# One expert's two batches as a row of 1280 slots in pieces of 512, 512 and 256 columns

## The chip, the cores and the metric

The kernel runs on one core of one Trainium2 chip. The metric is the device time of one execution in microseconds. A core has a matrix engine (TensorE, PE in the profile, with weight loads listed as PEld), a vector engine (VectorE, DVE), an activation engine (ScalarE, ACT), GpSimd (POOL) and a queue engine (SyncE, SP); DMA queues are fed by SP, ACT and POOL. PSUM, to which TensorE writes, has eight banks of 512 fp32 columns on each of 128 partitions.

## The reference, cut to what matters

An attention layer with a delta rule over 2 x 2048 tokens of width 128 comes first, with a residual and a layer norm; the change does not touch it. Then a mixture of 8 experts, in which each token goes to its two best experts, with room for 640 tokens for each expert and each of the two batches (`capacity = 2048*2/8*1.25`):

```python
h1 = jnp.einsum('ebcm,emh->ebch', dispatch, w1)      # 128 -> 448
h3 = jnp.einsum('ebcm,emh->ebch', dispatch, w3)      # 128 -> 448
expert_out = jnp.einsum('ebch,ehm->ebcm', jax.nn.silu(h1) * h3, w2)   # 448 -> 128
final = jnp.einsum('ebcm,bsec->bsm', expert_out, combine_mask)
x = _layernorm(x + final)
```

## The kernel before, in words

Up to about 320 us the kernel does the attention, the first norm, the choice of experts, and scatters each token with its row number and its gate weight into `slots_in`, a DRAM table of 2 x 8 x 640 slots. The expert phase follows, and after it the last norm, which reads the summed rows back (`rows_l`), normalises them on DVE and ACT and stores them.

The expert phase works in 16 **units**, one for each expert e and batch `par`, numbered n = 2e + par. A unit is 640 slots, that is five tiles of 128 (CT = 5). All five engines have a list of their own for it, written out by hand, and meet by semaphores:

- **PE** (`unit`, L974): `hidden` makes the 7 chunks of 128 hidden rows (w1 has three and a half, w3 as many; the two halves share one chunk). It runs them over 320 columns (HALF) twice. Each fill of a bank is three matmuls in fp32r, high and low parts of weights and slots (L953), and the fills go round the five banks HB = 1 to 5. Then `flip` transposes the five tiles of the next unit (L912), and `down` multiplies each tile with w2 in plain fp32: 4 chunks a tile, two matmul instructions each in the profile, so 8 a tile and 40 a unit (L968). Results of tiles 0 to 2 go to bank 6, of tiles 3 and 4 to half of bank 7; the other half of bank 7 and bank 0 take the transposes.
- **ACT** (`unit`, L1215): `gate` takes silu of a w1 chunk out of PSUM (L1204), eight a unit; `w_high` rounds half of the next expert's weights (L1117); `turn` copies the transposes (L1198); `y_out` scales the five result tiles by the gate weights into `ye` (L1212). y_out of a unit comes before the gates of the next one.
- **DVE** (`unit`, L1566): `rows` works out the target rows of the unit (L1549 to L1556) and waits until older results of that batch have landed; `gated` multiplies silu by the w3 chunk out of PSUM into `hb` (L1539); `w_low` and `x_low` make the low parts (L1476, L1563).
- **POOL** (`send_back`, L1698): one indirect DMA for each result tile adds its rows into `x1_store` (L1705); 80 in all.
- **SP**: `load_slots` (L578) brings the next units' slots, `load_weights` (L543) the next expert's w13 and w2. At the end `rows_l` of batch 0 is read when all of batch 0's sums have landed, then batch 1's (L603).

A bank is given back by its last reader: a w1 chunk by ACT's silu, a w3 chunk and the shared one by DVE's product (waits at L947 to L952).

Of the kernel before, what the change touches and what calls it, by code (L numbers as in the profile page):

```python
# [29 lines left out]
HALF = CAP // 2  # L30
# [109 lines left out]
HB = (1, 2, 3, 4, 5)  # L140
XB, YB, REST = 0, 6, 7

YT = 3


def chunks_of(s):

    i, g = s % 4 - 1, s // 4
    return (i, FC + 1 + i, g) if i >= 0 else (FC, None, g)


def fill_of(s):

    i, g = s % 4 - 1, s // 4
    return HID * g + (1 + 2 * i if i >= 0 else 0)


def filled_by(fill):

    i, g = fill % HID, fill // HID  # L160
    return 4 * g + (i + 1) // 2, i % 2 == 1


def flipped(k):

    return (XB, slice(0, YT * P), slice(0, YT * P)) if k == 0 else (REST, slice(256, 512), slice(YT * P, CAP))


def build(nc, x, xT, WkT, WqT, Wvb, Wg, Wo, norm_w, gateT, w13_in, w2, out):
# [14 lines left out]
    with ctx:  # L184
# [120 lines left out]
        hs = sb("hs", [P, 4, HALF])  # L305
# [9 lines left out]
        hb = sb("hb", [P, 2, FC + 1, CAP])  # L315
# [6 lines left out]
        row = sb("row", [P, 2, CT], U32)  # L322
        gs = sb("gs", [P, 2, CT])
# [141 lines left out]
        def result_at(i):  # L465
            return ps[:, YB, P * i:P * i + P] if i < YT else ps[:, REST, P * (i - YT):P * (i - YT) + P]

# [7 lines left out]
        def _(sp):  # L475
# [67 lines left out]
            def load_weights(e, we):  # L543
# [3 lines left out]
                wait(sp, y_mm, 4 * (e - 1))  # L547
# [9 lines left out]
            for p in range(NP + LAST):  # L557
# [14 lines left out]
                if p == NP + 1:  # L572
                    load_weights(0, 0)
                    load_weights(1, 1)
# [18 lines left out]
            with sp.Fori(0, E // 2 - 1) as i:  # L593
                for we in (1, 0):
                    e = 2 * i + 2 - we
                    load_slots(2 * e + 2, 0)
                    load_weights(e + 1, 1 - we)
                    load_slots(2 * e + 3, 1)

# [12 lines left out]
        def _(pe):  # L612
# [308 lines left out]
            def flip(n, par):  # L921
# [3 lines left out]
                wait(pe, ye_ready, CT * (n - 1))  # L925
# [4 lines left out]
            def hidden(n, e, we, par, first=False):  # L930
                pe.wait_ge(wl_ready, 2 * e + 2)
                if not first:
                    pe.wait_ge(xl_ready, 2 * n + 2)
                wh = w13h[:, we].rearrange("p k f -> p (k f)")
                wl = w13l[:, we].rearrange("p k f -> p (k f)")
                for s in range(8):
                    c1, c3, g = chunks_of(s)
                    cols = slice(HALF * g, HALF * g + HALF)
                    if first and s % 4 == 0:

                        pe.wait_ge(xl_ready, 1 + g)
                    for k, c in enumerate((c1, c3)):
# [4 lines left out]
                        old, m = (fill - 5, n) if fill >= 5 else (10 + fill if fill < 4 else 9, n - 1)  # L947
                        group, first = filled_by(old)
                        if first:
                            wait(pe, hs_ready, 8 * m + group + 1)  # L950
                        else:
                            wait(pe, h_ready, 8 * m + group + 1)  # L952
                        for t, (w_, x_) in enumerate(((wh, xeTh), (wh, xeTl), (wl, xeTh))):  # L953
                            last = mm(ps[:, HB[fill % 5], 0:HALF], w_[:, P * c:P * c + P], x_[:, par, cols],  # L954
# [3 lines left out]
            def down(n, e, we, par, ahead=True):  # L958
                pe.wait_ge(h_ready, 8 * n + 4)
                pe.wait_ge(w2_ld[we], 2 * (8 * e + 16 - 8 * we))  # L960
                wait(pe, ye_ready, CT * n)
                for i in range(CT):
                    if i == HALF // P:
                        pe.wait_ge(h_ready, 8 * n + 8)
                    if i == YT and ahead:
                        pe.wait_ge(xl_ready, 2 * n + 3)
                    for c in range(FC + 1):
                        last = mm(result_at(i), hb[:, par, c, P * i:P * i + P], w2s[:, we, c, :],  # L968
                                  start=(c == 0), stop=(c == FC))
                    if i in (YT - 1, CT - 1):  # L970
                        last.then_inc(y_mm, 1)

            pe.wait_ge(slot_ready, NP)
            def unit(e, we, par, ahead=True, first=False):  # L974
                n = 2 * e + par
                hidden(n, e, we, par, first)
                if ahead:
                    flip(n + 1, 1 - par)
                down(n, e, we, par, ahead)

            flip_first()
            for e in range(2):
                for par in range(2):
                    unit(e, e, par, first=(e, par) == (0, 0))
            with pe.Fori(1, E // 2 - 1) as i:
                for we in range(2):
                    for par in range(2):
                        unit(2 * i + we, we, par)
            for e in range(E - 2, E):
                for par in range(2):  # L990
                    unit(e, e % 2, par, ahead=(e, par) != (E - 1, 1))

        @block.scalar
        def _(act):
# [118 lines left out]
            def w_high(e, we, k):  # L1113

                act.wait_ge(ew_ld[we], 8 * e + 16 - 8 * we)
                wait(act, h_mm, 16 * (e - 1))
# [76 lines left out]
            def turn(n, par):  # L1193
                act.wait_ge(xeT_mm, n + 1)
                wait(act, h_mm, 8 * (n - 1))
# [4 lines left out]
            def gate(n, s):  # L1200
                act.wait_ge(h_mm, 8 * n + s + 1)
                wait(act, h_ready, 8 * n + s - 3)
                src, to = (slice(0, P), slice(0, P)) if s % 4 else (slice(0, FT), slice(FT, P))
                af(hs[to, s % 4, :], ps[src, HB[fill_of(s) % 5], 0:HALF], ACT.Silu).then_inc(hs_ready, 1)  # L1204

            def y_out(n, par):
                wait(act, y_back[par], CT * (8 * n - 8 * par))
                act.wait_ge(row_ready, n + 1)
                for i in range(CT):
                    if i in (0, YT):  # L1210
                        act.wait_ge(y_mm, 2 * n + 1 + i // YT)
                    af(ye[:, par, i, :], result_at(i), ACT.Identity,  # L1212
                       scale=gs[:, par, i:i + 1]).then_inc(ye_ready, 1)

            def unit(e, we, par, ahead=True):  # L1215
                n = 2 * e + par
                for s in range(8):
                    gate(n, s)
                    if ahead and s == 5:
                        w_high(e + 1, 1 - we, par)  # L1220
                if ahead or par == 0:
                    turn(n + 1, 1 - par)
                y_out(n, par)

            turn_first()
            for e in range(2):
                for par in range(2):
                    unit(e, e, par)
            with act.Fori(1, E // 2 - 1) as i:
                for we in range(2):  # L1230
                    for par in range(2):
                        unit(2 * i + we, we, par)
            for e in range(E - 2, E):
                for par in range(2):
                    unit(e, e % 2, par, ahead=e < E - 1)
# [19 lines left out]
        def _(dve):  # L1255
# [216 lines left out]
            def w_low(e, we, k):  # L1472

                dve.wait_ge(wh_ready, 2 * e + k + 1)
                wait(dve, h_mm, 16 * (e - 1))
# [56 lines left out]
            def gated(n, par, s):  # L1532
                dve.wait_ge(hs_ready, 8 * n + s + 1)
                if s == 0:
                    wait(dve, y_mm, 2 * (n - 1))
                c, c3, g = chunks_of(s)
                rows_ = slice(0, P) if c3 else slice(FT, P)
                at = HB[(fill_of(s) + (1 if c3 else 0)) % 5]
                v.tensor_tensor(hb[rows_, par, c, HALF * g:HALF * g + HALF], ps[rows_, at, 0:HALF], hs[rows_, s % 4, :],  # L1539
                                ALU.mult).then_inc(h_ready, 1)  # L1540

            def rows(n, par, first=False):

                if first:
# [9 lines left out]
                wait(dve, y_back[par], CT * (8 * n - 8 * par))  # L1554
                v.tensor_copy(gs[:, par, :], xe[:, par, :, D + 1])
                v.tensor_copy(row[:, par, :], row_f[:]).then_inc(row_ready, 1)  # L1556
# [9 lines left out]
            def unit(e, we, par, ahead=True, clear=False, first=False):  # L1566
                n = 2 * e + par
                rows(n, par, first)
                for s in range(8):
                    gated(n, par, s)  # L1570
                    if clear and s == 1:

                        v.memset(hb[0:FT, par, FC, :], 0.0)
# [166 lines left out]
```

## Time and profile before

| | |
|---|---|
| runs, us | 533.47, 534.72, 725.83 (median 534.72) |
| profiled execution, us | 530.58, of which span 528.8 |
| mean granted TensorE clock | 0.964 |
| busy in the span | PE 91%, PEld 76%, DVE 63%, ACT 62%, POOL 61% |
| expert phase, by the chain of waits | first hidden matmul 321.32, last result matmul ends 502.46 |

The profile is one execution; its own time is 4.1 us under the median of the runs. Busy shares are means over all stages, and the expert phase is read from views of its own stretch. Busy time of PE is modelled from pipelined matmuls, so the spacing of starts says more than the duration of one.

### The profile page before, as it was taken

The page shows a single profiled execution, that of the slowest core. Times are in us where ns is not written, and L with a number is a line of the kernel's source. Part 1 is how long each engine was busy: PE and PEld are TensorE (multiplying, and loading weights), DVE is VectorE, ACT ScalarE, POOL GpSimd, SP SyncE. Part 2 cuts the span into 40 slices and gives each one's busy share as a digit, 9 for nine tenths or more (in the row PEclk, how much of TensorE's full clock was granted, in tenths as well). Part 3 has the DMA queues.
Part 4 walks back from the last instruction along what each step waited for, and adds up shares of the span by engine and source line. Part 5 has one row for each costly group of instructions (what it writes and reads, how often), then busy time and mean ns, then how long its engine had stood idle before and what let it go on. Part 6 is the DMA issues. An engine that isn't in the chain of part 4 may idle for free.

```text
span 528.8 us, 18873 instructions
## 1 busy us (share of the span) xinstructions
PE 479.4 (91%) x7053; PEld 402.9 (76%) x7053; DVE 331.0 (63%) x1315; ACT 328.4 (62%) x915; POOL 320.9 (61%) x441
## 2 busy tenths in 40 slices
PE   6989999999999999999989887999999999999900
PEld 4666766767777777777766587999999999999900
DVE  4536657867688686877967954654555545555344
ACT  3636767677777877777746624555555455555466
POOL 3053628757678676786874570556777667767650
PEclk9999999999999999999989997999999999999955
DMA  3358873672555645547274232354654536543366
GB/s 95 32 88 225 264 122 41 101 98 30 69 48 69 83 45 71 53 53 95 33 161 59 34 46 82 47 107 58 129 108 58 110 50 131 103 59 34 31 141 203
DMA packets 154164, 45.83 MB, mean 87 GB/s; under 512 B 107040, under 2 KB 148640, under 8 KB 154080
## 3 DMA queue, kind: packets, MB, share of 16 engines
q1 hardware_dynamic: 132208, 29.60, 28.8%
q0 software_dynamic: 20288, 9.51, 19.2%
q10 hardware_dynamic: 1584, 5.59, 2.8%
q8 instruction: 54, 0.88, 0.7%
q14 instruction: 30, 0.25, 0.1%
HBM read 21.13 MB, written 23.55 MB: 84 GB/s over the span
## 4 chain that ended last, share of the span: by engine, by line
PE 69%; DMA 8%; POOL 8%; issue 5%; ACT 4%; DVE 3%; SPq 2%; POOLq 1%; ACTq 0%; DVEq 0%
PE ps L954 19%; PE ps L968 14%; PE ps L692 4%; PE ps L677 3%; POOL slots_in L1664 3%; PE ps L649 3%; PE ps L652 2%; POOL xs L1647 2%; PE ps L912 2%; POOL prod L1646 2%; PE ps L716 2%; PE ps L844 2%; DMA a_diag<-hb 2%; PE ps L706 1%; PE ps L818 1%
## 5 line engine op out<-in xcount | busy, mean ns | idle before, releaser
L1705 POOL DMA_INDIRECT x_store<-xk,row x80 | 123.5, 1544 | 69.6 <-ACT xk L1212 47.0
L1664 POOL DMA_INDIRECT slots_in<-x,slot x64 | 99.7, 1557 | 25.4 <-issue 17.1
L1539 DVE TENSOR_TENSOR hb<-ps,hs 128x320 f32<-128x320 f32 (+1 forms) x128 | 62.9, 491 | 55.5 <-ACT hs L1204 54.9
L1204 ACT ACTIVATE hs<-ps 128x320 f32<-128x320 f32 (+1 forms) x128 | 55.8, 436 | 36.3 <-PE ps L954 35.5
L968 PE MATMUL ps<-w2s,hb 128*128 128x128 f32 x640 | 74.1, 275 | 0.0
L968 PEld LDWEIGHTS ps<-w2s,hb 128*128 128x128 f32 x640 | 72.8, 192 | 0.0
L954 PE MATMUL ps<-xeTh,w13h 128*128 128x320 f32 x224 | 71.6, 320 | 1.0 <-DVE xeTl L1563 1.0
L954 PE MATMUL ps<-xeTh,w13l 128*128 128x320 f32 x224 | 70.2, 313 | 0.0
L954 PE MATMUL ps<-xeTl,w13h 128*128 128x320 f32 x224 | 70.2, 313 | 0.0
L1212 ACT ACTIVATE xk<-ps,gs 128x128 f32<-128x128 f32 x80 | 24.2, 365 | 45.4 <-PE ps L968 45.4
L1646 POOL TENSOR_TENSOR prod<-a,xs 128x28 f32<-128x28 f32 (+11 forms) x120 | 33.4, 278 | 25.1 <-DVE xs L1374 16.3
L954 PEld LDWEIGHTS ps<-xeTh,w13h 128*128 128x128 f32 x224 | 43.2, 193 | 1.3 <-issue 1.3
L954 PEld LDWEIGHTS ps<-xeTl,w13h 128*128 128x128 f32 x224 | 43.1, 193 | 0.0
L954 PEld LDWEIGHTS ps<-xeTh,w13l 128*128 128x128 f32 x224 | 43.1, 192 | 0.0
L1678 POOL TENSOR_TENSOR Vk<-V,sq 128x256 f32<-128x256 f32 x16 | 10.6, 660 | 51.7 <-ACT sq L1045 51.7
L1647 POOL TENSOR_TENSOR xs<-xs,prod 128x28 f32<-128x28 f32 (+11 forms) x120 | 33.9, 282 | 9.4
L1062 ACT ACTIVATE TT<-x32T 32x256 f32<-32x256 f32 x64 | 26.5, 414 | 16.6 <-DVE x L1316 16.0
L677 PE MATMUL ps<-y,xTs 128*128 128x512 f32 x64 | 32.7, 601 | 1.4 <-ACT y L1006 0.9
L692 PE MATMUL ps<-gq,xTs 128*128 128x512 f32 x64 | 33.8, 610 | 0.0
L652 PE MATMUL ps<-xeTh,w13h 128*128 128x256 f32 x99 | 33.1, 335 | 0.0
L653 PE MATMUL ps<-xeTl,w13h 128*128 128x256 f32 x99 | 27.9, 281 | 0.0
L654 PE MATMUL ps<-xeTh,w13l 128*128 128x256 f32 x99 | 27.8, 280 | 0.0
(206 smaller groups left out, 1067.6 us busy)
## 6 DMA issues: line engine op xcount, KB each, us to landing
slots_in<-zeros ACTq DMA_DIRECT2D x10, 520.0 KB, 4.8
xe<-slots_in SPq DMA_DIRECT2D x15, 325.0 KB, 3.0
w<-w_in SPq DMA_DIRECT2D x8, 448.0 KB, 4.0
xTs<-xT SPq DMA_DIRECT2D x4, 512.0 KB, 4.8
a_diag<-hb SPq DMA_DIRECT2D x64, 32.0 KB
inv<-xs SPq DMA_DIRECT2D x16, 128.0 KB
xi<-inv SPq DMA_DIRECT2D x16, 128.0 KB, 3.4
xk<-x SPq DMA_DIRECT2D x8, 256.0 KB, 4.0
```

The costliest lines, as they stand in the source:

```text
L652: mm(to, hi, xhs[:, r], start=True, stop=False)
L653: mm(to, hi, xls[:, r], start=False, stop=False)
L677: mm(ps[:, to, :], xTs[:, b, cols(n)], y[:, n % YR, b].rearrange("p h t -> p (h t)"), start=True, stop=True).then_inc(fill_mm, 1)
L692: mm(ps[:, to, :], xTs[:, b, cols(n)], gq[:, n % 2, b].rearrange("p h t -> p (h t)"), start=True, stop=True).then_inc(fill_mm, 1)
L954: last = mm(ps[:, HB[fill % 5], 0:HALF], w_[:, P * c:P * c + P], x_[:, par, cols], start=(t == 0), stop=(t == 2))
L968: last = mm(result_at(i), hb[:, par, c, P * i:P * i + P], w2s[:, we, c, :], start=(c == 0), stop=(c == FC))
L1204: af(hs[to, s % 4, :], ps[src, HB[fill_of(s) % 5], 0:HALF], ACT.Silu).then_inc(hs_ready, 1)
L1539: v.tensor_tensor(hb[rows_, par, c, HALF * g:HALF * g + HALF], ps[rows_, at, 0:HALF], hs[rows_, s % 4, :], ALU.mult).then_inc(h_ready, 1)
L1646: link(g.tensor_tensor(pr_, bc(a16[r, j + 1:, j], 2, j + 1), bc(xs[r, 0, j, 0:j + 1], 1, m), ALU.mult))
L1647: link(g.tensor_tensor(xs[r, 0, j + 1:, 0:j + 1], xs[r, 0, j + 1:, 0:j + 1], pr_, ALU.subtract))
L1664: g.indirect_dma_start(out=xs_d[:, :], out_offset=bass.IndirectOffsetOnAxis(ap=to, axis=0), in_=x1[:, p % 2, j, k, :], in_offset=None, com ...
L1705: g.indirect_dma_start(out=x1_d[:, :], in_=ye[:, par, i, :], in_offset=None, out_offset=bass.IndirectOffsetOnAxis(ap=row[:, par, i:i + 1], ...
```

## The change: what it does

An expert is now one row of ten tiles, both batches side by side, cut into pieces a, b and c of 4, 4 and 2 tiles (512, 512 and 256 columns). Expert 0 has four pieces of 3, 2, 3 and 2 tiles. `hidden(piece)` runs the seven chunks once over the piece's columns. The fills go round four banks, HB = 2 to 5; banks 0 and 1 take the transposes, and a piece's results go half to bank 6 and half to bank 7. `hb` holds two pieces of 512 columns.

The order on PE for an expert is: hidden(a), down(c of the expert before), hidden(b), flip of the next expert's batch 0, down(a), hidden(c), flip of its batch 1, down(b). ACT and DVE follow the same order; y_out goes by pieces and halves. `row` and `gs` get four buffers instead of two, so that `rows` waits for the landings of two experts before, and POOL's loop runs over two experts. SP's order becomes w13, slots of batch 0, slots of batch 1, w2; w2 waits for the last down of the expert two before.

```diff
-HB = (1, 2, 3, 4, 5)
-XB, YB, REST = 0, 6, 7
+HB = (2, 3, 4, 5)
+XB, YB = (0, 1), (6, 7)
+WIDE = 4 * P
+def pieces(first):
+    return ((0, 3), (3, 5), (5, 8), (8, 10)) if first else ((0, 4), (4, 8), (8, 10))
...
-        hs = sb("hs", [P, 4, HALF])
+        hs = sb("hs", [P, 4, WIDE])
-        hb = sb("hb", [P, 2, FC + 1, CAP])
+        hb = sb("hb", [P, 2, FC + 1, WIDE])
...
+            def hidden(piece):
+                pe.wait_ge(wl_ready, 2 * piece.e + 2)
...
+                n = P * piece.tiles
+                for s in range(4):
+                    for k, c in enumerate(chunks_of(s)):
+                        if c is None:
+                            continue
+                        fill = fill_of(s) + k
+                        if fill >= 4:
+                            base, (group, alone) = piece.groups, filled_by(fill - 4)
+                        else:
+                            base, (group, alone) = piece.groups - 4, filled_by(fill + 4 if fill < 3 else 3)
+                        wait(pe, hs_ready if alone else h_ready, base + group + 1)
+                        for t, (w_, x_) in enumerate(((wh, xh_), (wh, xl_), (wl, xh_))):
+                            last = mm(ps[:, HB[fill % 4], 0:n], w_[:, P * c:P * c + P], x_,
+                                      start=(t == 0), stop=(t == 2))
+                    last.then_inc(h_mm, 1)
+            def down(piece):
+                pe.wait_ge(h_ready, piece.groups + 4)
+                pe.wait_ge(w2_ld[piece.we], 2 * (8 * piece.e + 16 - 8 * piece.we))
+                for k in range(2):
+                    if not piece.very_first:
+                        wait(pe, ye_ready, 2 * CT * piece.e + piece.start - (0 if k else piece.late))
+                    for t in piece.halves[k]:
+                        i = t - piece.start
+                        for c in range(FC + 1):
+                            last = mm(result_at(piece, k, t), hb[:, piece.turn, c, P * i:P * i + P],
+                                      w2s[:, piece.we, c, :], start=(c == 0), stop=(c == FC))
+                    last.then_inc(y_mm, 1)
+            def first_expert():
+                a, b, c, d = (Piece(0, 0, j) for j in range(4))
+                flip_first()
+                hidden(a)
+                hidden(b)
+                down(a)
+                flip(1, 1)
+                down(b)
+                hidden(c)
+                flip(2, 0)
+                hidden(d)
+                flip(3, 1)
+                down(c)
+            def expert(e, we, ahead=True):
+                a, b, c = (Piece(e, we, j) for j in range(3))
+                hidden(a)
+                down(Piece(e - 1, 1 - we, -1))
+                hidden(b)
+                if ahead:
+                    flip(2 * e + 2, 0)
+                down(a)
+                hidden(c)
+                if ahead:
+                    flip(2 * e + 3, 1)
+                down(b)
...
+            def gates(piece, weights=None):
+                for s in range(4):
+                    gate(piece, s)
+                    if weights and s == 1:
+                        w_high(*weights)
+            def y_out(piece):
+                e, we = piece.e, piece.we
+                for k in range(2):
+                    act.wait_ge(y_mm, 2 * piece.ahead + k + 1)
+                    for t in piece.halves[k]:
+                        par, i = divmod(t, CT)
+                        if i == 0 or t == piece.start:
+                            wait(act, y_back[par], 16 * CT * e)
+                            act.wait_ge(row_ready, 2 * e + par + 1)
+                        af(ye[:, par, i, :], result_at(piece, k, t), ACT.Identity,
+                           scale=gs[:, 2 * we + par, i:i + 1]).then_inc(ye_ready, 1)
+            def expert(e, we, ahead=True):
+                a, b, c = (Piece(e, we, j) for j in range(3))
+                gates(a, (e + 1, 1 - we, 0) if ahead else None)
+                y_out(Piece(e - 1, 1 - we, -1))
+                gates(b, (e + 1, 1 - we, 1) if ahead else None)
+                if ahead:
+                    turn(2 * e + 2, 0, c.groups)
+                y_out(a)
+                gates(c)
+                if ahead:
+                    turn(2 * e + 3, 1, c.groups + 4)
+                y_out(b)
...
             def rows(e, we, par, first=False):
-                wait(dve, y_back[par], CT * (8 * n - 8 * par))
+                if not (isinstance(e, int) and e < 2):
+                    dve.wait_ge(y_back[par], 16 * CT * (e - 1))
...
+            def expert(e, we, ahead=True):          # DVE
+                rows(e, we, 0)
+                gated(a, (e + 1, 1 - we, 0) if ahead else None)
+                rows(e, we, 1)
+                gated(b, (e + 1, 1 - we, 1) if ahead else None)
+                if ahead:
+                    x_low(2 * e + 2, 0)
+                gated(c)
+                if ahead:
+                    x_low(2 * e + 3, 1)
```

## Rows read from the trace of the kernel before

**Rows 1.** Busy time by stretch: engines with (instructions), granted clock, DMA share, GB/s.
```profile
341.80:364.16 22.36, 22.36 (x177) 22.35 (x176) 12.29 (x34) 12.41 (x33) 15.28 (x11) 1.00 0.52 92
```
**Rows 2.** The chain of waits, one period of the units: start, length, what.
```profile
386.76 4.47 PE ps L968 x40
391.23 6.17 PE ps L954 x42
397.94 4.47 PE ps L968 x40
```
**Rows 3.** Instructions in order of time: 320-column hidden matmuls of unit 6.
```profile
391.36 0.31 PE L954 MATMUL ps<-xeTh,w13l 128*128 128x320 f32 x1
...
392.97 0.31 PE L954 MATMUL ps<-xeTl,w13h 128*128 128x320 f32 x1
```
**Rows 4.** The same view, 256-column fp32r matmuls of the attention stage.
```profile
285.93 0.28 PE L653 MATMUL ps<-xeTl,w13h 128*128 128x256 f32 x1
...
286.76 0.28 PE L654 MATMUL ps<-xeTh,w13l 128*128 128x256 f32 x1
```
**Rows 5.** The lower clock: busy time by stretch, then its matmuls in order.
```profile
323.50:326.50 3.00, 3.00 (x13) 3.00 (x12) 1.42 (x3) 0.87 (x2) 0.00 (x0) 0.50 0.32 105
...
323.59 0.47 PE L954 MATMUL ps<-xeTh,w13l 128*128 128x320 f32 x1
...
324.65 0.47 PE L954 MATMUL ps<-xeTh,w13h 128*128 128x320 f32 x1
```
**Rows 6.** In order of time: the turn from unit 5's results to unit 6's gates.
```profile
390.98 0.39 PE L954 MATMUL ps<-xeTh,w13h 128*128 128x320 f32 x1
...
391.26 0.63 ACT L1212 ACTIVATE xk<-ps,gs 128x128 f32<-128x128 f32 x2 [0.90 <-PE ps L968]
...
391.92 0.43 ACT L1204 ACTIVATE hs<-ps 64x320 f32<-64x320 f32 x1
...
392.48 0.49 DVE L1539 TENSOR_TENSOR hb<-ps,hs 64x320 f32<-64x320 f32 x1 [1.32 <-ACT hs L1204]
```
**Rows 7.** Groups by line and shape, DVE and ACT, 330 to 502.5 us.
```profile
L1563 DVE TENSOR_TENSOR xeTl<-ps,xeTh 128x384 fp32r<-128x384 f32 x15 | 8.4, 558 | 0.0
L1563 DVE TENSOR_TENSOR xeTl<-ps,xeTh 128x256 fp32r<-128x256 f32 x15 | 6.4, 425 | 0.0
L1555 DVE COPY gs<-xe 128x5 f32<-128x5 f32 x15 | 2.6, 171 | 23.1 <-DMA x_store<-xk,row 23.1
...
L1198 ACT ACTIVATE xeTh<-ps 128x384 fp32r<-128x384 f32 x15 | 7.3, 485 | 0.0
L1198 ACT ACTIVATE xeTh<-ps 128x256 fp32r<-128x256 f32 x15 | 5.8, 384 | 1.6
```
**Rows 8.** Page, part 6, DMA issues: count, KB each, median us to landing.
```profile
xe<-slots_in SPq DMA_DIRECT2D x15, 325.0 KB, 3.0
w<-w_in SPq DMA_DIRECT2D x8, 448.0 KB, 4.0
```
**Rows 9.** The end in order of time: POOL's last tiles and ACT's results.
```profile
498.75 1.54 POOL L1705 DMA_INDIRECT x_store<-xk,row  x1 [0.30 <-issue]
501.89 1.54 POOL L1705 DMA_INDIRECT x_store<-xk,row  x1 [1.59 <-ACT xk L1212]
...
507.42 1.54 POOL L1705 DMA_INDIRECT x_store<-xk,row  x1 [0.30 <-issue]
509.27 1.54 POOL L1705 DMA_INDIRECT x_store<-xk,row  x1 [0.30 <-issue]
...
500.78 0.88 ACT L1212 ACTIVATE xk<-ps,gs 128x128 f32<-128x128 f32 x3 [2.32 <-PE ps L968]
```
**Rows 10.** The chain of waits at the end.
```profile
497.98 4.48 PE ps L968 x40
...
509.27 3.27 DMA x_store<-xk,row
...
512.55 2.88 DMA xTs<-x_store
```

More of the change, by code:

```diff
@@ L928, in flip @@
                 last.then_inc(xeT_mm, 1)
[L930 to L942, printed above, removed]
+            def hidden(piece):
+                pe.wait_ge(wl_ready, 2 * piece.e + 2)
+                if piece.very_first:
+                    pe.wait_ge(xl_ready, 1)
+                elif piece.end <= CT:
+                    pe.wait_ge(xl_ready, 4 * piece.e + 2)
+                else:
+                    pe.wait_ge(xl_ready, 4 * piece.e + 4)
+                wh = w13h[:, piece.we].rearrange("p k f -> p (k f)")
+                wl = w13l[:, piece.we].rearrange("p k f -> p (k f)")
+                xh_, xl_ = (x_[:].rearrange("p a c -> p (a c)")[:, piece.cols] for x_ in (xeTh, xeTl))
+                n = P * piece.tiles
+                for s in range(4):
+                    for k, c in enumerate(chunks_of(s)):
                         if c is None:
@@ L985, in _ @@
+            pe.wait_ge(slot_ready, NP)
+            first_expert()
+            expert(1, 1)
             with pe.Fori(1, E // 2 - 1) as i:
                 for we in range(2):
[L987 to L991, printed above, removed]
+                    expert(2 * i + we, we)
+            expert(E - 2, 0)
+            expert(E - 1, 1, ahead=False)
@@ L1115, in w_high @@
                 act.wait_ge(ew_ld[we], 8 * e + 16 - 8 * we)
-                wait(act, h_mm, 16 * (e - 1))
+                if not (isinstance(e, int) and e < 2):
+                    act.wait_ge(h_mm, 12 * (e - 1) + 4)
                 af(w13h[:, we, k, :], w13[:, we, k, :], ACT.Copy).then_inc(wh_ready, 1)
@@ L1215, in unit, with gate @@
[L1215 to L1228, printed above, removed]
+            def gate(piece, s):
+                act.wait_ge(h_mm, piece.groups + s + 1)
+                wait(act, h_ready, piece.groups + s - 3)
+                src, to = (slice(0, P), slice(0, P)) if s else (slice(0, FT), slice(FT, P))
+                n = P * piece.tiles
+                af(hs[to, s, 0:n], ps[src, HB[fill_of(s) % 4], 0:n], ACT.Silu).then_inc(hs_ready, 1)
@@ new lines, in first_expert @@
+            def first_expert():
+                a, b, c, d = (Piece(0, 0, j) for j in range(4))
+                turn_first()
+                gates(a)
+                gates(b, (1, 1, 0))
+                y_out(a)
+                turn(1, 1, 0)
+                y_out(b)
+                gates(c, (1, 1, 1))
+                turn(2, 0, 8)
+                gates(d)
+                turn(3, 1, 16)
+                y_out(c)
+            def expert(e, we, ahead=True):
[5 more added lines that the diff above has]
+                    turn(2 * e + 2, 0, c.groups)
+                y_out(a)
+                gates(c)
+                if ahead:
+                    turn(2 * e + 3, 1, c.groups + 4)
+                y_out(b)
@@ L1229, in _ @@
+            first_expert()
+            expert(1, 1)
             with act.Fori(1, E // 2 - 1) as i:
                 for we in range(2):
[L1231 to L1235, printed above, removed]
+                    expert(2 * i + we, we)
+            expert(E - 2, 0)
+            expert(E - 1, 1, ahead=False)
+            y_out(Piece(E - 1, 1, -1))
@@ L1530, in _, with gated, rows @@
                 at(place, p - 6)
[L1532 to L1542, printed above, removed]
+            def gated(piece, weights=None):
+                if not piece.no_older:
+                    dve.wait_ge(y_mm, 2 * (piece.ahead - 1))
+                n = P * piece.tiles
+                for s in range(4):
+                    dve.wait_ge(hs_ready, piece.groups + s + 1)
+                    c, c3 = chunks_of(s)
+                    rows_ = slice(0, P) if s else slice(FT, P)
+                    at = HB[(fill_of(s) + (1 if s else 0)) % 4]
+                    v.tensor_tensor(hb[rows_, piece.turn, c, 0:n], ps[rows_, at, 0:n], hs[rows_, s, 0:n],
+                                    ALU.mult).then_inc(h_ready, 1)
+                    if piece.no_older and s == 1:
+                        v.memset(hb[0:FT, piece.turn, FC, :], 0.0)
+                    if weights and s == 1:
+                        w_low(*weights)
+            def rows(e, we, par, first=False):
+                n = 2 * e + par
                 if first:
@@ L1564, in x_low, with first_expert @@
                                     ALU.subtract).then_inc(xl_ready, 1)
[L1566 to L1573, printed above, removed]
-                    if ahead and s == 5:
-                        w_low(e + 1, 1 - we, par)
-                if ahead or par == 0:
-                    x_low(n + 1, 1 - par)
-            x_low(0, 0, (0, 1))
-            for e in range(2):
-                for par in range(2):
-                    unit(e, e, par, clear=e == 0, first=(e, par) == (0, 0))
+            def first_expert():
+                a, b, c, d = (Piece(0, 0, j) for j in range(4))
+                x_low(0, 0, (0, 1))
+                rows(0, 0, 0, first=True)
+                gated(a)
+                gated(b, (1, 1, 0))
+                x_low(1, 1)
+                rows(0, 0, 1)
+                gated(c, (1, 1, 1))
+                x_low(2, 0)
+                gated(d)
+                x_low(3, 1)
+            def expert(e, we, ahead=True):
+                a, b, c = (Piece(e, we, j) for j in range(3))
+                rows(e, we, 0)
[7 more added lines that the diff above has]
+                    x_low(2 * e + 3, 1)
+            first_expert()
+            expert(1, 1)
             with dve.Fori(1, E // 2 - 1) as i:
@@ L1585, in _ @@
                 for we in range(2):
-                    for par in range(2):
-                        unit(2 * i + we, we, par)
+                    expert(2 * i + we, we)
             link.leave(E // 2 - 2)
-            for e in range(E - 2, E):
-                for par in range(2):
-                    unit(e, e % 2, par, ahead=e < E - 1)
+            expert(E - 2, 0)
+            expert(E - 1, 1, ahead=False)
             def offset(g):
```

128 lines of the change are left out of this document (52 added, 76 removed).

## The prediction

> **What bounds the kernel now.** I read the chain of waits first, then busy time by stretch, then the instructions in order of time. From the first hidden matmul to the last result matmul the chain runs through PE alone. A unit is 42 hidden matmuls in 6.17 us, five transposes and 40 result matmuls in 4.47 us, and the next unit's hidden matmuls follow at once [rows 2]. From the start of one down to the next is 11.18 us, of which 0.54 is the transposes. Two units are 22.36 us, and in such a stretch PE is busy for 22.36 us at granted clock 1.00; ACT and DVE are busy for 12.4 and 12.3, POOL for 15.3 [rows 1]. So there is no PE gap that a later placing of the results could close. In this phase the change can win only if the same products cost PE less in wider matmuls, and it loses wherever PE now has to wait. After PE's end comes a tail of POOL, landing, load and norm [rows 9, 10].
>
> **The change part by part.**
>
> *Width of the hidden matmuls.* At 320 columns twelve starts lie between 391.36 and 392.97, eleven steps in 1.61: 0.1467 us each (42 of them make 6.17 [rows 2, 3]). At 2.4 GHz one column a cycle would be 0.1333, so 0.0134 is extra. The 256-column matmuls of the same type lie seven steps in 0.83 apart, 0.1186 [rows 4]; a column a cycle is 0.1067, extra 0.0119. At granted clock 0.50, that is 1.2 GHz, four steps take 1.06: 0.265 for 320 columns, no extra [rows 5]. The open price is that of 512 columns, which no row shows. Upper end: the extra grows with the columns, 1.6 x 0.1467 = 0.2347. Lower end: no extra, 0.2133. A fixed extra of 0.013 gives 0.2263, a line through both widths gives 0.2310; I take their middle, 0.2285, since both ends of that line are rows of the same kind of matmul. Seven experts have two pieces of 512 and one of 256: 42 x 0.2285 + 21 x 0.1186 = 9.60 + 2.49 = 12.09 against 84 x 0.1467 = 12.32: minus 0.23 an expert, minus 1.6 in all (ends minus 6.1 and plus 0.2). Expert 0 has 384 and 256: by the line 42 x 0.1748 + 42 x 0.1186 = 12.32, nothing. Down and flip keep their number and width.
>
> The Trainium skill, TensorE: Matmul & The Clock Gate, section Back-to-back issue gap, gives N / 2.4 + 2.5 ns as the warm gap between matmuls taken by themselves, 0.2158 us at 512 columns; by that, as an estimate, the seven experts would win 5.4 us. The same formula gives 0.1358 at 320, where the trace has 0.1467 [rows 3], so here the trace does not agree at the width that it shows.
>
> *Four banks instead of five, and the short piece.* Fill 4 of a piece reuses the bank of fill 0, so it waits for the silu and the product of group 0; before, with five banks, fill 5 did. Take piece c, which starts right behind down(a), as unit 6 starts behind unit 5's down. There hidden starts at 390.98, ACT scales the last two result tiles from 391.26 to 391.89, starts the silu at 391.92 for 0.43, and DVE's product starts at 392.48 for 0.49 [rows 6]. ACT is thus free 0.91 after hidden's start. For 256 columns I scale by the copies: 485 to 384 ns over 128 columns on ACT, 558 to 425 on DVE, so 0.79 and 1.04 ns a column [rows 7]; silu 0.38, product 0.42. The bank comes back at 0.91 + 0.03 + 0.38 + 0.08 + 0.42 and about 0.1 for the release: 1.92. Fill 4 is due after 12 matmuls, 12 x 0.1186 plus 0.08 that the first one takes longer: 1.50. So PE waits 0.4 in piece c, a wait that did not exist: with 320 columns and five banks the bank came back at about 2.1 and was due at 0.08 + 15 x 0.1467 = 2.28. If ACT were free at once, the first fill's end (0.44, and 0.2 of drain) would give 1.65 and a wait of 0.15; if the later groups slip too, I allow 0.7. Seven times: plus 2.8 (1.0 to 4.9). In a wide piece the same chain is 0.77 + 0.2 + 0.58 + 0.08 + 0.69 + 0.1 = 2.42 against 12 x 0.2285 + 0.08 = 2.82: 0.4 to spare, nothing. Queued behind the waiting matmul are only the rest of hidden(c) and flip; ACT and DVE have the slack of rows 1.
>
> *Expert 0, piece d.* Flip stands right in front of hidden(d), with no down between. ACT has the last silu of c, then the two turn copies, before d's first silu; DVE has x_low before d's first product. With the last silu to 0.2 + 0.48, the two copies to about 1.6 and the second x_low to 2.2 after hidden(c)'s end, the product ends near 2.7; fill 4 is due at 0.55 + 1.50 = 2.05. Plus 0.7, between 0 and 1.
>
> *The tail.* POOL starts a tile every 1.85 us (507.42 to 509.27) and its first tile 1.1 us after ACT starts scaling (500.78 to 501.89) [rows 9]. Before, five tiles were left: POOL started at 501.89, 0.57 ahead of PE's end at 502.46, and its last tile started 6.81 after that end [rows 9, 10]. Now, counted back from PE's end T: down(c) 1.79, down(b) 3.57, hidden(c) 2.89 with its wait, so down(a) ends at T - 8.25 and its first half at T - 10.04; POOL starts at T - 8.9 and has all ten tiles of the last expert ahead: last start T - 8.9 + 9 x 1.85 = T + 7.7. No tile on the way comes late (the last one is ready at about T + 1). Plus 0.9 (0 to 1.9, if a tile more is left over). Batch 0's last tile is the fifth, at T - 1.5 instead of 498.75, that is T - 3.7; its norm has 1.5 us before batch 1's rows come, as those move by 0.9 too, so it adds nothing.
>
> *What lies beside PE.* SP: slots of the next batch 0 are asked for after `rows`, during down(b), and land in about 3.0 [rows 8], over 8 us before their flip; those of batch 1 after gated(a), 8 us before theirs. w13 takes 4.0 and is needed 15 us later; w2, now last in SP's queue, waits for down(c) of the expert two before and is needed most of an expert later. DVE's `rows` waited 23.1 us for landings [rows 7]; with four buffers that goes, but PE idled for none of it, and the next thing late is silu. POOL needs 18.5 of some 22.4 us an expert, so its queue drains; ACT's wait for batch 1's landings comes 10 us after them. A second down half waits for results scaled one piece before, done in all but the last down(c), where it is within 0.1. If POOL's cover went, each tile would cost its 1.85.
>
> **Sum:** -1.6 + 2.8 + 0.7 + 0.9 = +2.8. The profiled execution took 530.58, so 533.4 on its footing. The two near runs, 533.47 and 534.72, stand 2.9 and 4.1 over the profile and the median of the runs shown is the latter; on their middle, 534.1, I get **536.9**.
>
> **The rivals.**
> 1. *Wide matmuls shed the extra.* The extra belongs to something that fp32 matmuls show less of: 40 take 4.47 [rows 2], 0.1118 for 256 cycles, 0.005 extra. Then 512 costs 0.2183, an expert 11.66, minus 4.6 in all, and with the waits and tail 533.9; with the smallest waits (1.0 and 0) 531.4. Against it stand both fp32r widths. The Trainium skill's formula named above is of this kind. Chance 0.15.
> 2. *The extra is a share of the columns.* 0.0134 of 0.1333 is 10.1%, 0.0119 of 0.1067 is 11.2%: the rows bear this nearly as well. 512 costs 0.2347, the wide pieces win nothing, and 538.7 comes out. Chance 0.18.
> 3. *Slower: the four banks bind in every piece.* Place: fill 4 of each piece. It decides from the point where silu and product on 512 columns, with their release, take over 0.4 longer than I scaled from 256 and 384. Half a microsecond past it costs 0.5 in each wide piece and 0.9 in c, 1.9 an expert, 13.3 over seven; with -1.6, 0.7 and 0.9, about 547. For it: no row has 512 columns, and ACT's free time is late by y_out. Against: both engines are at 55% [rows 1]. Chance 0.08.
>
> **How the numbers follow.** The forecast (532.8 to 541.0 with all its unknowns at one end) has 0.55, and 0.04 is for something not in these rows. 2% is 10.7 us, about what a measurement of this kernel tells from no change. Forecast and rivals 1 and 2 lie inside it; rival 3 lies outside; even 512 columns without extra save only 6.1. Faster 0.03, within 0.88, slower 0.09. The range goes from rival 1 with small waits, less the spread of the runs, to the forecast's own upper end, which takes in rival 2: 530.5 to 541.0.
>
> **What would show it.** Starts of the 512-column matmuls 0.226 to 0.231 apart (0.218: rival 1; 0.235: rival 2); PE idle some 0.4 before fill 4 of each c, ended by DVE's product, and none in a and b (there: rival 3); POOL's last tile 7.7 after PE's end. It is wrong if PE waits for something I gave cover: slots, landings, or result banks.

## The result and the profile after

The changed kernel takes **541.22 us** in the median of ten runs, the kernel before 533.82; the ratio is **1.0144, interval 1.0098 to 1.019**. The ratio is that of the fast runs, without 613.5 and 546.04 of the changed kernel and 725.83 and 538.24 of the kernel before, which the medians hold. The changed kernel is slower, by 5.2 to 10.1 us, which is less than 2%. The forecast was 536.9 in a range of 530.5 to 541.0: the direction came as forecast, the loss is more than twice the forecast one, and the time lies just outside the range. A later set of runs of the same kernel (e9) gave 1.010, interval 1.0013 to 1.0188.

The profiled execution took 540.97 with a span of 539.2. First the chain of waits over one expert (start, length, what), which answers to [rows 2]:

```profile
374.89 4.90 PE ps L986 x21
379.79 1.78 PE ps L1000 x16
381.58 4.92 PE ps L986 x21
...
392.20 1.34 PE ps L986 x9
...
397.66 0.46 PE ps L986 x2
```

From one hidden(a) to the next, 374.89 to 397.66, are 22.77 us; two units took 22.36. The 42 wide matmuls take 4.90 + 4.92. Of piece c's 21 matmuls the chain holds only nine, from 392.20: it comes to PE there from another engine. Busy time by stretch, the line that answers to [rows 1], and the end behind the last result matmul:

```profile
374.65:397.42 22.77, 22.62 (x157) 20.44 (x155) 11.79 (x30) 12.00 (x28) 15.38 (x10) 1.00 0.53 90
512.35:539.20 26.85, 0.00 (x0) 0.00 (x0) 11.57 (x80) 16.68 (x50) 7.71 (x5) 0.57 0.69 171
```

PE is no longer busy all the time (22.62 of 22.77), at the same granted clock of 1.00. The spacing of the wide matmuls, in order of time, beside the 0.1467 of [rows 3]:

```profile
374.97 0.40 PE L986 MATMUL ps<-xeTl,w13h 128*128 128x512 f32 x1
...
375.90 0.39 PE L986 MATMUL ps<-xeTh,w13l 128*128 128x512 f32 x1
```

From the first of these to the fifth, four steps, are 0.93: 0.233 each, against the 0.2285 of the forecast. And piece c of one expert on three engines, the place that answers to [rows 6]:

```profile
390.66 0.63 ACT L1273 ACTIVATE xk<-ps,gs 128x128 f32<-128x128 f32 x2 [1.00 <-PE ps L1000]
...
391.31 0.89 ACT L1256 ACTIVATE hs<-ps 64x256 f32<-64x256 f32 x2
...
391.66 0.19 PEld L986 LDWEIGHTS ps<-xeTh,w13l 128*128 128x128 f32 x1
391.72 0.93 DVE L1618 TENSOR_TENSOR hb<-ps,hs 64x256 f32<-64x256 f32 x2 [3.06 <-ACT hs L1256]
391.77 0.28 PE L986 MATMUL ps<-xeTh,w13l 128*128 128x256 f32 x1
...
392.20 0.19 PEld L986 LDWEIGHTS ps<-xeTh,w13h 128*128 128x128 f32 x1 [0.36 <-DVE hb L1618]
392.20 0.39 PE L986 MATMUL ps<-xeTh,w13h 128*128 128x256 f32 x1
...
392.43 0.28 PE L986 MATMUL ps<-xeTl,w13h 128*128 128x256 f32 x1
```

The twelfth matmul starts at 391.77, the next at 392.20 instead of 391.89: 0.31 of waiting for the bank, and the step after it is 0.23 instead of 0.12, another 0.10. The weight loads (PEld) show what that 0.10 goes with: the load for the matmul at 391.77 started 0.11 ahead of it, the one for the matmul at 392.20 only together with it. Between them the chain is the forecast one: ACT finishes the results at 391.29, then the silu, then the product, the first of whose two instructions ends at 392.15.

The expert phase, first hidden to last result matmul, was 181.14 (321.32 to 502.46) and is 185.66 (326.69 to 512.35): plus 4.5. The tail was 26.34 and is 26.85: plus 0.5. The rest of this execution's difference, 5.4, lies ahead of the experts in code that the change does not touch; as an estimate, half of it and more is TensorE's lower clock (granted 0.50 from 38.4 to 48.6).

### The profile page after: what moved, and what is told of

Read it like the earlier page. It is cut to its first block, busy times and chain, and to the rows that moved or that the text cites. A ratio compares the mean times of both kernels' runs of the same rounds, so it can differ in the third digit from the quotient of the medians.

```text
span 539.2 us, 18464 instructions
## 1 busy us (share of the span) xinstructions
PE 486.4 (90%) x6906; PEld 391.8 (73%) x6906; DVE 326.0 (60%) x1287; ACT 326.0 (60%) x887; POOL 321.7 (60%) x441
## 4 chain that ended last, share of the span: by engine, by line
PE 67%; DMA 8%; POOL 8%; issue 6%; ACT 5%; DVE 4%; SPq 2%; POOLq 0%; ACTq 0%; DVEq 0%
PE ps L986 17%; PE ps L1000 13%; PE ps L724 4%; PE ps L709 3%; POOL slots_in L1757 3%; PE ps L681 3%; PE ps L684 2%; POOL xs L1740 2%; POOL prod L1739 2%; PE ps L748 2%; DMA inv<-xs 2%; PE ps L944 2%; PE ps L758 1%; PE ps L703 1%; PE ps L850 1%
## 5 line engine op out<-in xcount | busy, mean ns | idle before, releaser
L1798 POOL DMA_INDIRECT x_store<-xk,row x80 | 124.9, 1561 | 73.6 <-ACT xk L1273 47.7
L1618 DVE TENSOR_TENSOR hb<-ps,hs 64x512 f32<-64x512 f32 (+5 forms) x100 | 58.5, 585 | 82.7 <-ACT hs L1256 82.1
L1256 ACT ACTIVATE hs<-ps 64x512 f32<-64x512 f32 (+5 forms) x100 | 51.1, 511 | 47.6 <-PE ps L986 26.5
L986 PE MATMUL ps<-xeTh,w13h 128*128 128x512 f32 (+2 forms) x175 | 65.7, 375 | 2.5 <-DVE hb L1618 1.1
L986 PE MATMUL ps<-xeTl,w13h 128*128 128x512 f32 (+2 forms) x175 | 62.3, 356 | 0.0
L986 PE MATMUL ps<-xeTh,w13l 128*128 128x512 f32 (+2 forms) x175 | 61.9, 354 | 0.0
L1273 ACT ACTIVATE xk<-ps,gs 128x128 f32<-128x128 f32 x80 | 26.2, 365 | 41.0 <-PE ps L1000 40.8
L986 PEld LDWEIGHTS ps<-xeTh,w13h 128*128 128x128 f32 x175 | 33.8, 193 | 9.2 <-DVE hb L1618 3.4
L986 PEld LDWEIGHTS ps<-xeTh,w13l 128*128 128x128 f32 x175 | 33.6, 192 | 4.5
L986 PEld LDWEIGHTS ps<-xeTl,w13h 128*128 128x128 f32 x175 | 33.9, 194 | 3.7
```

The lines of the kernel that those rows point to most:

```text
L986: last = mm(ps[:, HB[fill % 4], 0:n], w_[:, P * c:P * c + P], x_, start=(t == 0), stop=(t == 2))
L1256: af(hs[to, s, 0:n], ps[src, HB[fill_of(s) % 4], 0:n], ACT.Silu).then_inc(hs_ready, 1)
L1618: v.tensor_tensor(hb[rows_, piece.turn, c, 0:n], ps[rows_, at, 0:n], hs[rows_, s, 0:n], ALU.mult).then_inc(h_ready, 1)
L1798: g.indirect_dma_start(out=x1_d[:, :], in_=ye[:, par, i, :], in_offset=None, out_offset=bass.IndirectOffsetOnAxis(ap=row[:, 2 * we + par, ...
```

## The experiments

Theory A: the expert phase loses because wide matmuls win nothing (the extra time is a share of the columns) and because PE waits where a short piece meets four banks. Rivals: the order of pieces makes the waits, not the banks (B); the attention stage is slower through moved buffers (C); the extra is fixed, and 512 has a price of its own (D); PE's clock in the attention stage falls more often than before (E).

### e1: the kernel before with four banks

```diff
-HB = (1, 2, 3, 4, 5)
+HB = (1, 2, 3, 4)
...
-old, m = (fill - 5, n) if fill >= 5 else (10 + fill if fill < 4 else 9, n - 1)
+old, m = (fill - 4, n) if fill >= 4 else (12 + fill if fill < 2 else 8 + fill, n - 1)
```

> The kernel before, with its fills going round four banks instead of five, nothing else. Theory A (the changed kernel loses in the expert phase: wide matmuls win nothing because the extra time is a share of the columns, 0.233 us at 512, and PE waits for a bank wherever a short piece meets four banks): the first reused bank is due 0.08 + 12 x 0.147 = 1.84 after a unit's start and comes back at about 2.1, so PE waits some 0.26 in each unit, 16 times, 4 us, ratio 1.008, and no wait elsewhere in the unit. Rival B (the number of banks does not matter, the new order of pieces does): no wait, ratio 1.000.

Ratio 1.010, interval 1.0064 to 1.0136. The chain of waits:

```profile
394.71 1.77 PE ps L954 x12
396.50 4.76 PE ps L954 x30
...
406.28 1.77 PE ps L954 x12
```

A unit takes 11.57 here (394.71 to 406.28) instead of 11.18, and hidden is cut after twelve matmuls, at fill 4. The number of banks alone costs the old order 0.39 in this unit. It is made otherwise than expected: 0.18 of waiting at fill 4 instead of 0.26, 0.10 more in the step behind it, as in piece c, and 0.08 in the step behind the first matmul of fill 8, where no loss was expected. B falls as the whole reason.

### e2: the kernel before with moved buffers

```diff
         hs = sb("hs", [P, 4, HALF])
+        moved = sb("moved", [P, 4, 4 * P - HALF])
```

> The kernel before, with an unused tile of 192 x 4 columns behind hs, so that hb and the tiles behind it lie where the changed kernel's hb begins. Rival C (part of the loss lies in the attention stage, whose buffers lie elsewhere in memory: the first hidden matmul came at 326.7 in the changed kernel's profile, 321.3 before): ratio 1.004 to 1.010, first hidden matmul near 326. Theory A: the later start is a matter of the one execution (TensorE at the lower clock from 38 to 49 us): ratio 1.000, and the unit takes 11.18 as before.

Ratio 0.9992, interval 0.9957 to 1.0027; first hidden matmul at 323.17, a unit 11.18. C falls, as far as it rests on where hb begins; the tiles behind hb lie elsewhere than in the changed kernel, whose hb is smaller.

### e3: five banks in the changed kernel

```diff
-HB = (2, 3, 4, 5)
-XB, YB = (0, 1), (6, 7)
+HB = (1, 2, 3, 4, 5)
+XB, YB = (0, 7), (6, 7)
...
-                down(a)
-                flip(1, 1)
+                flip(1, 1, 0)
+                down(a, 1)
...
+                    if k and turned is not None:
+                        pe.wait_ge(xl_ready, 2 * turned + 1)
```

> The changed kernel with five banks for the fills: bank 1 goes to them, and the second part of the transposes shares bank 7 with the second half of the results again, with the waits that this needs; in expert 0 the flip stands before down(a). Theory A: piece c's wait of 0.4 shrinks to 0.1, expert 0's waits in b and d (0.5 and 0.8) shrink to 0.1 and 0.3, so an expert takes 22.4 instead of 22.77 and the whole is some 3.2 us under the changed kernel, ratio to before about 1.008; 512 columns still take 0.233. Rival B: the waits come from the order (results before the gates on ACT), banks do not help: 22.77 and 1.014.

Ratio 1.0084, interval 1.0044 to 1.0123. The chain of waits:

```profile
394.35 4.91 PE ps L987 x21
...
410.06 2.56 PE ps L987 x21
...
416.74 0.47 PE ps L987 x2
```

Piece c now runs through, 21 matmuls in 2.56, and an expert takes 22.39 (394.35 to 416.74). That is all that widening wins once no bank is waited for: two units took 22.36. The 0.4 of the changed kernel's expert was the wait, and width wins nothing. The ratio does not come down to 1: expert 0 and the tail are left. In expert 0 the expectation missed. Its pieces b and d shrink, but PE now waits 0.67 ahead of b, whose fill 0 takes the bank of a's fill 5 and so waits for a's last silu:

```profile
330.24 0.49 ACT L1259 ACTIVATE hs<-ps 128x384 f32<-128x384 f32 x1 [0.56 <-PE ps L987]
...
330.87 0.36 PE L987 MATMUL ps<-xeTh,w13h 128*128 128x256 f32 x1 [0.67 <-ACT hs L1259]
```

### e4: pieces of 512, 384 and 384

```diff
-    return ((0, 3), (3, 5), (5, 8), (8, 10)) if first else ((0, 4), (4, 8), (8, 10))
+    return ((0, 3), (3, 5), (5, 8), (8, 10)) if first else ((0, 4), (4, 7), (7, 10))
```

> The changed kernel with experts 1 to 7 cut into 512, 384 and 384 columns instead of 512, 512 and 256; expert 0 as it was. Theory A: 384 columns take 0.175, hidden sums to 21 x (0.233 + 2 x 0.175) = 12.25, and the short piece's wait goes, as fill 4 is due at 2.18 and the bank comes back at about 2.16: an expert takes 22.3 instead of 22.77, ratio about 1.008. Rival B (what is lost is lost at the meeting of results and gates, whatever the width): the wait stays at about 0.4, 22.7, ratio 1.013.

Ratio 1.0025, interval 0.9993 to 1.0057. The chain of waits:

```profile
374.27 4.90 PE ps L986 x21
...
396.60 0.47 PE ps L986 x2
```

Only the cut changed, with four banks as they were, and the wait is gone: 22.33 an expert (374.27 to 396.60). In experts 1 to 7 the short piece and the four banks make the wait together; taking away either is enough. The ratio came lower than the 1.008 expected: besides the experts the tail is no longer than before (POOL's last tile starts 6.7 after PE's end; 6.81 before), so that expert 0 is left.

### e5: the widths by themselves

```diff
+            for n in (512, 448, 384, 320, 256, 192, 128):
+                for r in range(5):
+                    for t, (w_, x_) in enumerate(((wh, xh_), (wh, xl_), (wl, xh_))):
+                        mm(ps[:, HB[r], 0:n], w_[:, P * r:P * r + P], x_[:, 0:n], start=(t == 0), stop=(t == 2))
...
+            for r in range(12):
+                mm(ps[:, HB[r % 5], 0:512], wh[:, P * (r % 5):P * (r % 5) + P], xh_[:, 256:768], start=True, stop=True)
```

> The kernel before with, on PE alone behind its last result matmul, the hidden matmuls again over 512, 448, 384, 320, 256, 192 and 128 columns, fifteen of each width in the same round of three operands, and then 24 over 512 columns each of which is a product of its own in the next bank (twelve with one weight block, twelve with five). The results are not used. Theory A (the extra time is a share of the columns): 0.233 at 512, 0.205 at 448, 0.176 at 384, 0.147 at 320, 0.118 at 256, 0.088 at 192. Rival D (a fixed extra for each matmul of 0.013, and 512 costs more for a reason of its own, a whole bank): 0.233, 0.200, 0.173, 0.147, 0.119, 0.093. If the extra at 512 comes from adding into one bank, the 24 single products take less than 0.233; otherwise as much.

One profiled execution, at granted clock 1.00 in this stretch. The first matmul of each width (of 512 the second), in order of time, and the last group of single products:

```profile
505.13 0.41 PE L999 MATMUL ps<-xeTl,w13h 128*128 128x512 f32 x1
...
508.41 0.37 PE L999 MATMUL ps<-xeTh,w13h 128*128 128x448 f32 x1
...
511.49 0.34 PE L999 MATMUL ps<-xeTh,w13h 128*128 128x384 f32 x1
...
514.13 0.31 PE L999 MATMUL ps<-xeTh,w13h 128*128 128x320 f32 x1
...
516.34 0.28 PE L999 MATMUL ps<-xeTh,w13h 128*128 128x256 f32 x1
...
518.13 0.25 PE L999 MATMUL ps<-xeTh,w13h 128*128 128x192 f32 x1
518.22 0.28 PE L999 MATMUL ps<-xeTl,w13h 128*128 128x192 f32 x1
...
519.78 0.25 PE L999 MATMUL ps<-xeTh,w13h 128*128 128x128 f32 x1
...
524.29 2.96 PE L1003 MATMUL ps<-xeTh,w13h 128*128 128x512 f32 x12
```

Fifteen steps of 448, 384, 320 and 256 columns take 3.08, 2.64, 2.21 and 1.79: 0.205, 0.176, 0.147 and 0.119 each; fourteen of 512 take 3.28, 0.234. From 320 up that is 0.458 to 0.460 ns a column: a share, as theory A says; a fixed extra would make 448 columns 0.200. Single products over 512 columns take as much (2.96 less the last one's 0.39, over eleven steps, 0.234), so it is not the adding into one bank; and 448 columns, less than a bank, cost as much a column as 512. At 192 columns the step is 0.111 (1.56 over fourteen steps), no longer a matter of columns; neither A nor D had that.

### e6 and e8: more dummy matmuls in the attention stage

```diff
                 if p == 4:
-                    keep_on(22)
+                    keep_on(27)
```

> The changed kernel with 27 instead of 22 dummy matmuls on PE in the attention stage at about 31 us, where its profile shows PE idle for 1.5 us and then at the lower clock for 10 us. Theory E (of the 7.4 us lost about 5 are in the expert phase and its tail, and some 2.4 come from the attention stage, where PE's clock falls more often than before): the lower clock at 38 to 49 us goes, first hidden matmul near 322, ratio 1.010 instead of 1.014. Rival (the lower clock there is luck of one execution and costs the mean nothing): ratio stays at 1.014.

Ratio 1.0112, interval 1.0046 to 1.0178, which holds both 1.010 and 1.014. The profile has no lower clock between 38 and 49, but its first hidden matmul came at 325.5. In e8 the same line stood in e7's kernel:

> The same with 27 dummy matmuls in the attention stage. Theory E: the lower clock at 38 to 49 us goes too, ratio 0.999 to 1.004, within the interval of before; the rival of the run with 27 dummy matmuls alone: as without them.

Ratio 1.0036, interval 1.0000 to 1.0073, as e7 without it; first hidden matmul at 330.1. So more dummy matmuls win nothing that these runs can tell. In e8 the lower clock is gone between 38 and 49 too, but stands at 73.9 to 84.2 instead. This does not settle E itself, whether the clock falls more often in the changed kernel, and the mean price of that stretch stays open.

### e7: five banks and even pieces together

> The changed kernel with five banks and pieces of 512, 384 and 384 together. Theory A: no piece waits for a bank any more in experts 1 to 7, an expert takes 22.35, as two units did before (22.36); what is left against before is expert 0 (about 1) and the tail (about 0.7) and the attention stage (about 2): ratio 1.003 to 1.008. If the wide pieces did win time by themselves, it would show here as under 22.2 an expert and a ratio under 1.000.

Ratio 1.0034, interval 0.9994 to 1.0074. The chain of waits:

```profile
393.24 4.90 PE ps L987 x21
...
415.60 0.47 PE ps L987 x2
```

An expert takes 22.36 (393.24 to 415.60), exactly the old price of two units. Nothing under 22.2 shows up, so no gain of the width was hidden by the waits.

### e9: the changed kernel again

> The changed kernel once more, unaltered. Account so far (theory A): experts 1 to 7 lose 0.41 each, expert 0 some 1.2 in its pieces b and d, the tail 0.7, together 4.8 us in every execution; the rest of the 7.4 us measured would be the attention stage. If that rest is real, the ratio is again near 1.014; if it was the luck of the clock in those executions, near 1.009.

Ratio 1.010, interval 1.0013 to 1.0188. The chain of waits has the same expert (379.19 to 401.93 is 22.74). The interval, from few runs, holds both 1.009 and 1.014, so this set does not tell whether the rest is real. The account of the expert phase and the tail, 4.8 us or 1.009, lies inside it and a little under the lower end of the first set's (1.0098).

### e10: the first silu of c ahead of results

```diff
-                y_out(a)
-                gates(c)
+                y_out(a, (0,))
+                gate(c, 0)
+                y_out(a, (1,))
+                gates(c, None, 1)
```

> The changed kernel, in which ACT takes the first silu of piece c ahead of the second half of a's results. Theory A (of piece c's wait of 0.4 a part is ACT still busy with results, the rest is the round of four banks itself): the chain becomes 0.44 + 0.2 + 0.38 + 0.08 + 0.42 + 0.1 = 1.6 against 1.5 due, PE waits 0.15 instead of 0.4, an expert takes 22.5 instead of 22.77, 1.8 us less in all. Rival (the banks alone set it): 22.77.

Ratio 1.0052, interval 1.0011 to 1.0094. Piece c on PE, in order of time:

```profile
391.45 0.28 PE L986 MATMUL ps<-xeTh,w13l 128*128 128x256 f32 x1
391.66 0.39 PE L986 MATMUL ps<-xeTh,w13h 128*128 128x256 f32 x1
...
392.12 0.39 PE L986 MATMUL ps<-xeTh,w13h 128*128 128x256 f32 x1
392.34 0.28 PE L986 MATMUL ps<-xeTl,w13h 128*128 128x256 f32 x1
```

A miss. The wait ahead of fill 4 fell as worked out (0.21 from 391.45 to 391.66, of which 0.09 is waiting), but the step behind it still loses 0.10, and so do fills 5 and 6, as the next group's silu now stands behind the results (fill 5: 0.22 from 392.12 to 392.34). An expert still takes 22.73 (374.59 to 397.32 in the chain). In theory A the wait was one; in fact taking it away at one fill moves the loss to the next two. The ratio is lower than the changed kernel's, but the period of an expert gives no reason for that, and the interval overlaps that of e9.

### e11 and e12: SP's order, and the kernel before again

```diff
-                    load_slots(2 * e + 2, 0)
                     load_weights(e + 1, 1 - we)
+                    load_slots(2 * e + 2, 0)
                     load_slots(2 * e + 3, 1)
```

> The kernel before, with SP asking for the next expert's weights ahead of both slot loads in the expert phase, and nothing else. In the changed kernel one early SP issue (the load of the diagonal blocks at about 31 us) takes 2.1 to 2.3 us, in every profile of the kernel before 1.5 to 1.6, though SP's program is the same up to there. If the rest of SP's program makes that, it shows here as 2.1; if not, 1.5. The expert phase is bound by PE, so the time stays: ratio 1.000.

Ratio 1.0011, interval 0.9977 to 1.0044, and the early issue took 1.57. That it is slow in the changed kernel is no matter of SP's program, though: in e10, whose SP program is the changed kernel's, it is not. SP's rows, the changed kernel and e10:

```profile
30.78 2.10 SPq L565 DMA_DIRECT2D ab<-a_diag  x1
```

```profile
30.78 1.57 SPq L565 DMA_DIRECT2D ab<-a_diag  x1
```

What makes the 0.5 stays open, and no run shows that it costs the whole anything.

> The kernel before once more, unaltered, as a measure of what two sets of executions of one kernel differ by: ratio 0.997 to 1.003; in its profile a unit of 11.18 and the attention stage at the lower clock or not, by chance.

Ratio 0.9984, interval 0.9947 to 1.002, a unit of 11.18, and no lower clock between 38 and 49. Two sets of one kernel thus differ by about what the interval says.

## Why the prediction was wrong

- **Bound: right.** PE had no gap to close, and e7's expert at the old price says that it is still bound by the same work.
- **Width: the step that failed.** The forecast took 0.2285 for 512 columns, the middle of a fixed extra (0.2263) and a line through two rows (0.2310), and from it a term of -1.6; measured are 0.233 to 0.234, and the term is nothing (42 x 0.2335 + 21 x 0.1193 = 12.31 against 12.32). That both ends of the line are rows speaks for the line and not for the middle. The line itself is too flat (0.439 ns a column against 0.453 from 320 to 512 in e5), as a 256-column matmul already costs a little more a column: 0.463 in [rows 4], 0.466 in e5, against 0.458. Each row by itself, divided by its columns, gave nearly the same price, and so the share: rival 2, with 0.2347 and 538.7, had this right at a chance of 0.18. The Trainium skill's formula (TensorE: Matmul & The Clock Gate, Back-to-back issue gap) gives 0.2158 at 512 columns; the trace has 0.233, and rival 1, of its kind, fell.
- **Four banks and piece c: right in place and cause, in size partly by luck.** Forecast 0.4 an expert, measured 0.41 (22.77 less 22.36). But it is made otherwise than forecast: 0.31 of waiting and 0.10 that the next matmul loses behind a wait, which the forecast did not have. Rival 3 did not come: the wide pieces have no wait.
- **Expert 0: undersized.** d was forecast with 0.7 and takes 0.76 more than its matmuls (3.33 against 2.57). Its cause was as forecast: x_low stands ahead of d's first product. But b, which I gave nothing without a reason, takes 0.48 more (3.05 against 2.57): it too is a short piece on four banks, and it starts right behind hidden(a), whose last fills still hold banks. So it loses most at fill 2 (0.26 and 0.22 instead of 0.12 each), and not at fill 4, where the forecast looked in c and d:

```profile
333.88 0.28 PE L986 MATMUL ps<-xeTh,w13l 128*128 128x256 f32 x1
334.14 0.39 PE L986 MATMUL ps<-xeTh,w13h 128*128 128x256 f32 x1
334.36 0.28 PE L986 MATMUL ps<-xeTl,w13h 128*128 128x256 f32 x1
```

- **Tail: right in its course, its size on the high side.** POOL's last tile starts 7.5 after PE's end (519.87 against 512.35), forecast 7.7; the tail grew by 0.5 against 0.9.

```profile
506.89 5.46 PE ps L1000 x48
...
519.87 3.19 DMA x_store<-xk,row
```

- **The sum.** 0.0 + 2.9 + 1.2 + 0.5 is 4.6, not 2.8. The two stretches of the profile show 4.5 and 0.5. Of the 0.4 that the terms leave out, some 0.2 are in the last expert, whose c loses 0.07 more and whose last two downs, back to back, have one step of 0.20 instead of 0.11; the rest is not placed. As an estimate over many runs, the span less half of the time at the lower clock, from each run's mean granted clock, is 517.4 in the mean of ten executions of the changed kernel and 512.4 in that of 27 of the kernel before (beside e1 to e4): 5.0. The other 2.4 of the 7.4 are then more time at the lower clock (42.6 against 37.9 us); later sets of the kernel before had 39.9 and 40.9, e9's of the changed kernel 42.0. The profiles lean the same way: five of the six of the changed kernel and its variants with 22 dummy matmuls (all but e7) show the lower clock in the attention stage between 38 and 50 us, and one of the six of the kernel before and its variants (e5). That is one execution of each, and no run shows what in the change would make it; e9's interval holds the ratio with and without it. This part stays open.
- **Range.** Its upper end took in rival 2 and larger waits, but counted the footing of the runs at 0.6 either way and nothing for the clock of the attention stage.

## What to carry to other kernels

Before widening a matmul, take the step per column at two widths that are clearly bound by columns; if it is the same, wider pieces win nothing. A round of n banks is to be checked at the shortest piece: the chain from its first fill over ACT and DVE back to the bank has fixed parts that do not shrink with the columns. A cut into more equal pieces cost nothing here that can be measured and took away much of what the unequal one lost (1.0025 against 1.0144). Where one piece follows another at once, the first fills of the second are to be checked against the last of the first: in expert 0 that cost 0.5 with four banks, and with five it came back as 0.67 ahead of the piece.

## What the runs showed of the hardware

- fp32r matmuls at granted clock 1.00 took 0.458 to 0.460 ns a column from 320 to 512 columns, 10% over one column a cycle of 2.4 GHz; at granted clock 0.50 there was no extra [rows 5]. Plain fp32 matmuls over 512 columns in the attention stage of the kernel before (L677, L692) started 0.430 to 0.432 apart, 1% over two cycles a column.
- Below 256 columns the step stops at about 0.111 us: 0.111 at 192 columns, 0.112 at 128. The Trainium skill (TensorE: Matmul & The Clock Gate, LDWEIGHTS (loading the stationary operand)) puts a weight load of 128 columns at 128 / 1.2 GHz, an estimate of 0.107; the floor lies near it, and no run here parts the one from the other.
- A fill whose bank came back only when PE had reached it cost 0.10 beyond the waiting, in the step behind it: 0.23 instead of 0.12 in piece c, 0.25 instead of 0.15 in e1, and again at fills that hardly waited in e10. At each of these places the weight load starts together with its matmul, where it otherwise starts some 0.11 or more ahead.
